# Routing weights of the first chunk spread unit by unit, chunks issued as units land, second sequence's weights stored later, k projected before they are turned

### What is the reference?

```
logits = xn @ gate_w.T;  scores = sigmoid(logits);  choice = scores + bias
groups = the 2 of 4 groups of experts with the largest sum of their best two
idx    = the 8 best experts within them
w      = scores[idx] / sum * 2.5
ffn    = sum_e w_e * down_e(silu(gate_e xn) * up_e xn) + shared(xn)
out    = x + attention(xn) @ Wo.T + bo + ffn
```

### Which lines change?

- On TensorE, at step 19, the projection of k (and values, where due) of the second sequence now stands before the turning of the routing weights instead of behind it.
- On SyncE, the two stores of turned weights are parted: the first sequence's is issued and waited for; the second's is issued behind the first chunk's spreading, and is waited for only before that sequence's first chunk is spread.
- The first chunk is spread unit by unit: four transfers of 128 KB instead of two of 256 KB. The first unit has a semaphore of its own, on which GpSimd's first weighing waits.
- Chunk 1 is issued when the first unit has landed, chunk 2 when the rest of chunk 0 has, chunk 3 when chunk 1 has. Before, chunks 1 and 2 were issued when chunk 0 had landed, and chunk 3 when chunk 2 had.

```diff
--- before.py
+++ after.py
@@ -207,7 +207,7 @@
         zeroed = sem("zeroed")
         has_var, has_rstd, has_xn, has_hi, has_raw, has_xt = sem("has_var"), sem("has_rstd"), sem("has_xn"), sem("has_hi"), sem("has_raw"), sem("has_xt")
         step, has_w_row = sem("step"), sem("has_w_row")
-        wt_out, spread_in = sem("wt_out"), [sem(f"spread_in{n}") for n in range(SPREAD_RING)]
+        wt_out, first_spread_in, spread_in = [sem(f"wt_out{b}") for b in range(B)], sem("first_spread_in"), [sem(f"spread_in{n}") for n in range(SPREAD_RING)]
         gate_full, gate_free, up_full = sem("gate_full"), sem("gate_free"), sem("up_full")
         hidden_full, weighted = sem("hidden_full"), sem("weighted")
         summed = sem("summed")
@@ -315,9 +315,22 @@
 
                     sp.wait_ge(weighted, (c - SPREAD_RING + 1) * CHUNK)
                 b, first = c * CHUNK // PAIRS, c * CHUNK % PAIRS * 2
+                if first == 0:
+                    sp.wait_ge(wt_out[b], 16)
                 rows = dram["wt"][b, first:first + 2 * CHUNK, :].rearrange("(i half) s -> half i s", half=2)
                 for half in range(2):
                     sp.dma_start(spread[half * I:(half + 1) * I, c % SPREAD_RING, :, :], rows[half].unsqueeze(0).to_broadcast([I, CHUNK, S])).then_inc(spread_in[c % SPREAD_RING], 16)
+
+            def spread_first():
+
+                sp.wait_ge(wt_out[0], 16)
+                rows = dram["wt"][0, 0:2 * CHUNK, :].rearrange("(i half) s -> half i s", half=2)
+                for i in range(CHUNK):
+                    for half in range(2):
+                        sp.dma_start(spread[half * I:(half + 1) * I, 0, i, :], rows[half, i:i + 1, :].to_broadcast([I, S])).then_inc(spread_in[0] if i else first_spread_in, 16)
+
+            def send_weights(b):
+                sp.dma_start(dram["wt"][b].rearrange("e (t p) -> t e p", t=TILES), wt[:, b, :]).then_inc(wt_out[b], 16)
 
             def fill_rows(n):
 
@@ -330,15 +343,17 @@
             for k, weighing in STEPS:
                 if k == SPREAD_AT:
                     sp.wait_ge(misc_free, MISC_FREE["wt", 0])
-                    for b in range(B):
-                        sp.dma_start(dram["wt"][b].rearrange("e (t p) -> t e p", t=TILES), wt[:, b, :]).then_inc(wt_out, 16)
-                    sp.wait_ge(wt_out, B * 16)
-
+                    send_weights(0)
                     sp.wait_ge(w_split, 2 * len(W_CHUNKS))
-                    for sent in range(SPREAD_RING):
-                        if sent in (1, 3):
-
-                            sp.wait_ge(spread_in[sent - 1], 32)
+                    spread_first()
+                    for b in range(1, B):
+                        send_weights(b)
+                    for sent in range(1, SPREAD_RING):
+
+                        if sent == 1:
+                            sp.wait_ge(first_spread_in, 32)
+                        else:
+                            sp.wait_ge(spread_in[sent - 2], 32)
                         spread_weights(sent)
                     sent = SPREAD_RING
                 for w in weighing:
@@ -389,7 +404,10 @@
                 r = routed_before(k)
                 c = r // CHUNK
                 pool.wait_ge(hidden_full, k + 1)
-                pool.wait_ge(spread_in[c % SPREAD_RING], (c // SPREAD_RING + 1) * 32)
+                if r == 0:
+                    pool.wait_ge(first_spread_in, 32)
+                else:
+                    pool.wait_ge(spread_in[c % SPREAD_RING], (c // SPREAD_RING + 1) * 32)
                 slot = hidden[:, place(k), :]
                 pool.tensor_tensor(slot, slot, spread[:, c % SPREAD_RING, r % CHUNK, :], ALU.mult).then_inc(weighted, 1)
 
@@ -1218,14 +1236,14 @@
                     transpose_inputs(1)
                 if k in LOGITS:
                     logits(LOGITS.index(k))
-                if k == SPREAD_AT:
-                    transpose_weights()
                 for b in range(B):
                     for w in range(2):
                         if k == QK_AT[b][w]:
                             project_qk(b, w)
                     if k == VALUES_AT[b]:
                         project_values(b)
+                if k == SPREAD_AT:
+                    transpose_weights()
                 if k in MAXIMA_AT:
                     if k == MAXIMA_AT[0]:
                         pe.wait_ge(fixed_in, B * 16)
```

### What does the profiler show before the change?

One profiled execution on the slowest core, in us unless ns is written; L12 is line 12 of the kernel. 1 busy time (PEld: TensorE's weight loads), 2 busy tenths in 40 slices (PEclk: granted clock), 3 DMA queues, 4 the chain that ended last, 5 costly groups with the idle time before them and its releaser, 6 DMA issues.

```text
span 179.2 us, 2787 instructions; the slowest of 8 cores (177.6 to 179.2 us)
## 1 busy us (share of the span) xinstructions
PE 172.1 (96%) x922; PEld 113.4 (63%) x922; DVE 120.7 (67%) x246; ACT 102.3 (57%) x204; POOL 95.4 (53%) x105
## 2 busy tenths in 40 slices
PE   5999999998999799999999999999999999999993
PEld 2386887885876366656556465655666565758683
DVE  0787888799375444949663898988888897742011
ACT  3368846533554111442525879787879788858520
POOL 3253202200234779999981698988878767420000
DMA  5798960284147389997778200000000000002002
GB/s 132 211 280 159 325 123 0 52 205 94 31 117 189 98 218 254 247 226 196 213 207 210 62 0 0 4 0 0 0 5 0 0 0 4 0 0 61 1 2 59
DMA packets 11814, 17.85 MB, mean 100 GB/s; under 512 B 2008, under 2 KB 5464, under 8 KB 11608
## 3 DMA queue, kind: packets, MB, share of 16 engines
q1 hardware_dynamic: 11432, 16.50, 35.8%
q0 software_dynamic: 96, 1.05, 2.9%
q10 hardware_dynamic: 272, 0.13, 0.2%
HBM read 13.87 MB, written 0.66 MB: 81 GB/s over the span
## 4 chain that ended last, share of the span: by engine, by line
PE 75%; DMA 11%; DVE 6%; SPq 4%; POOL 1%; issue 1%; ACT 1%; DVEq 0%; POOLq 0%
PE sums_ps L1070 11%; PE score_pair L1130 10%; PE quad L1109 10%; PE sums_ps L1157 10%; DMA raw<-wt_rows 5%; PE quad L992 5%; PE quad L994 5%; PE quad L993 5%; DMA raw<-in_wu 5%; PE quad L1079 4%; PE quad L1098 4%; PE misc_ps L988 2%; DMA wt_rows<-wt 1%; POOL hidden L394 1%; DVE hidden L786 1%; PE score_pair L1093 1%
## 5 line engine op out<-in xcount | busy, mean ns | idle before, releaser
L592 ACT ACTIVATE hidden<-score_pair 128x512 f32<-128x512 f32 x77 | 43.3, 598 | 19.1 <-PE score_pair L1130 14.5
L394 POOL TENSOR_TENSOR hidden<-hidden,raw 128x512 f32<-128x512 f32 x32 | 40.8, 1303 | 10.1 <-DMA raw<-wt_rows 6.2
L486 ACT ACTIVATE hidden<-quad 128x512 f32<-128x512 f32 x34 | 19.9, 599 | 30.1 <-PE quad L994 25.6
L831 DVE TENSOR_REDUCE parts<-quad 128x4 f32<-128x1024 f32 x28 | 33.6, 1219 | 2.7 <-PE quad L1109 2.3
L1130 PE MATMUL score_pair<-gate_up,kq_rows 120*128 120x512 f32 (+1 forms) x77 | 30.5, 441 | 0.1
L786 DVE TENSOR_TENSOR hidden<-quad,hidden 128x512 f32<-128x512 f32 x34 | 23.1, 687 | 9.0 <-ACT hidden L486 4.8
L992 PE MATMUL quad<-xt_hi,gate_up 128*128 128x512 f32 x66 | 28.0, 425 | 0.3 <-DVE hidden L786 0.2
L423 POOL TENSOR_TENSOR gate_up<-kq_rows,const 128x512 fp32r<-128x512 f32 x24 | 24.4, 1037 | 4.6 <-PE quad L1098 4.6
L1070 PE MATMUL sums_ps<-hidden,wd 128*128 128x512 f32 x52 | 25.3, 596 | 1.3 <-POOL hidden L394 1.2
L994 PE MATMUL quad<-xt_lo,gate_up 128*128 128x512 f32 x66 | 26.0, 394 | 0.0
L993 PE MATMUL quad<-xt_hi,gate_up 128*128 128x512 f32 x66 | 26.0, 394 | 0.0
(11 more groups left out here) (156 smaller groups left out, 215.3 us busy)
## 6 DMA issues: line engine op xcount, KB each, us to landing
raw<-wt_rows SPq DMA_DIRECT2D x32, 256.0 KB, 4.5
kq_rows<-kq_split SPq DMA_DIRECT2D x24, 128.0 KB, 2.4
wd<-in_wd SPq DMA_DIRECT2D x1, 1088.0 KB, 6.7
kq_rows<-in_fixed POOLq DMA_DIRECT2D x2, 512.0 KB, 6.9
raw<-in_wg SPq DMA_DIRECT2D x3, 256.0 KB, 5.4
raw<-in_wu SPq DMA_DIRECT2D x3, 256.0 KB, 8.3
x_rows<-in_x SPq DMA_DIRECT2D x1, 256.0 KB, 5.2
out<-result SPq DMA_DIRECT2D x1, 256.0 KB, 3.8
```

The lines of the kernel that those rows point to most:

```text
L394: pool.tensor_tensor(slot, slot, spread[:, c % SPREAD_RING, r % CHUNK, :], ALU.mult).then_inc(weighted, 1)
L592: act.activation(weights[kb][:, :, qb * P:(qb + 1) * P], bank("score", n, p).rearrange("p (j q) -> p j q", j=PER), ACT.Exp).then_inc(score ...
L831: V.tensor_reduce(out[:, (4, 5, 3, None, 2)[r], :], ps.rearrange("p i (j k) -> p j i k", j=PER), AX.XY, ALU.max, negate=True).then_inc(don ...
```

### How fast was the old version?

| | us |
|---|---|
| timed runs: 182.12, 182.9, 201.25; median | 182.9 |
| the profiled execution's own time | 180.99 |
| its span (slowest core, core 3) | 179.2 |
| spans of the eight cores | 177.6 to 179.2 |
| TensorE busy | 172.1 (96%) |
| VectorE busy | 120.7 (67%) |
| ScalarE busy | 102.3 (57%) |
| GpSimd busy | 95.4 (53%) |

### What happened to the run time?

New time over old: 0.9886, so faster.

The kernel after takes 180.15 us (median; 179.84 to 180.22), the one before 182.51 us (median, with one more run than in the table above). The ratio is 0.9886, 95% interval 0.9836 to 0.9935: faster by about 1.1%, within the predicted range and on the predicted side. Some executions of every kernel are a few per cent longer, with a lower granted clock on the cores that are late; the ratios leave them out, the medians in us do not.

The account below looks back on a forecast made before the run. TensorE, 96% busy, was taken to set the pace. Gains of 0.5, 1.4 and 0.3 us less 0.2 make 2.0 us: from about 182.5 to about 180.7 us, stated as 180.9 for losses on other cores, range 179.6 to 182.6.

Parts of the forecast that it names:

- TensorE sets the pace: From about 44 to 62 us TensorE is 96% busy, with two waits worth a number, 1.2 and 0.5 us.
- TensorE wins 1.4 us in front of its down matmuls and 0.3 us among them: Before the matmul at 60.80 us, 1.4 us lost; about 0.3 us more between second and third of four; both to be won.
- the estimated landing at 56.5 to 57.5 us: Chunk 1, issued perhaps 2 us earlier than at 53.27 us, lands at 56.5 to 57.5 us instead of 59.4.
- chunk 1 would share the queues with less of chunk 2: In the spreading, chunk 1 leaves earlier and shares the queues with less of chunk 2; no separate size given.
- projecting k ahead of the turn wins 0.5 us: Three matmuls projecting k of the second sequence fill the 0.5 us in which TensorE waited for the routing weights.
- 0.2 us reappear because the turn comes later: Turning the routing weights behind the projection of k comes perhaps 0.2 us later; this is taken off the gain.
- the sum: Gains on TensorE's path of 0.5, 1.4 and 0.3 us, less 0.2 us that reappears: 2.0 us.
- The strongest way to the other side: Queue crowded, chunk 1 or 3 lands later, TensorE waits 1 us more for GpSimd: 183.6 us; slower was given 0.03.

### Why was the prediction right in its time, and where its steps were not?

The main cause of the measured gain of 1.1% is the earlier issue of the second chunk of broadcast routing weights, chunk 1. TensorE stood still for GpSimd's weighing of that chunk's first unit on all eight cores before (waits of 0.5 to 1.2 us), and afterwards on one of eight. Counted from the making of the routing weights, the chunk was issued on the other seven at 7.8 to 8.1 us instead of 9.5 to 9.8 us, and GpSimd began it at 12.7 to 13.9 us instead of 14.9 to 15.8 us. Of the 1.54 us by which it was issued earlier on average over eight cores, 0.45 us came from waiting for one store instead of two, and 1.09 us from waiting for the first unit instead of the whole chunk. With the old rule for issuing chunks put back and everything else of the change kept, the gain was gone: ratio 1.0034 to the kernel before (0.9994 to 1.0074), and waits of 0.4 to 2.1 us for weighing stood on all eight cores again.

- **That TensorE sets the pace and that what it waits less reaches the end: held.** On seven cores TensorE was 1.0 to 1.8 us earlier behind its third group of down matmuls, and the last instruction was earlier by the same order: the mean of the spans fell by 1.18 us.
- **That TensorE wins 1.4 us in front of its down matmuls and 0.3 us among them, once the second chunk lands sooner: right in kind, and nearly in size on the core it was read from.** Between the second and third group of down matmuls TensorE had needed 4.4 to 5.2 us and then needed 3.8 us on seven cores. On the core of the profile that is 1.4 us; measured from the mean of the eight before it is 0.95 us: the profiled core was the worst of eight. Inside the third group 0.47 us were won, against the 0.3 us predicted. GpSimd began the chunk at 55.93 us on that core, sooner than the estimated landing at 56.5 to 57.5 us.
- **That chunk 1 would share the queues with less of chunk 2: this did not happen.** Chunk 2 was issued 1.3 us behind chunk 1 before the change, and 1.3 to 1.6 us behind it after, on seven cores. Chunk 1's transfer took 4.8 us instead of 6.1 us on the core that was profiled before, but 5.36 us instead of 5.56 us on average over eight. What carried the gain is that it left earlier.
- **That projecting k ahead of the turn wins 0.5 us: this step failed.** TensorE was 0.7 us ahead at its first down matmul (8.44 us instead of 9.15 us after the weights were made) and had lost it all at the second group (11.94 us against 11.88 us). It now waited 0.5 us for VectorE to set k apart. Three VectorE operations there took 2.28 us instead of 1.27 us, because GpSimd, which now had its first unit at 8 us instead of 9.7 us, weighed at the same time. Holding GpSimd's first weighing back until VectorE had finished brought them back to 1.27 us and took TensorE's wait away on all eight cores. The Trainium skill says in "SBUF — State Buffer", section "Who interferes with whom", that a VectorE tensor_scalar in its two-port mode and a GpSimd instruction take the same pair of SBUF ports, and that whichever starts first keeps it for its whole instruction. The traces agree: the three operations took 1.27 us alone, 2.28 us in the kernel after and 3.30 us with the turn put ahead, in steps of 1.0 us, beside GpSimd instructions of 1.3 us; the mode itself stands in no trace.
- **The new order still counts, for a reason that the prediction did not have.** By itself it showed no gain (0.9995 of the kernel before, 0.9959 to 1.0032): TensorE came 0.7 us earlier and waited longer for the same chunk. With the new spreading but the old order the kernel was at 0.9966 (0.9941 to 0.9991), with TensorE waiting 1.5 us for k on all cores. The order lets ScalarE and GpSimd finish splitting k, and VectorE begin setting it apart, 0.7 us sooner, so that one GpSimd operation fell upon it on seven of eight cores and none on the eighth, instead of two on all eight. In another execution of the same kernel it was two on two of the cores. With the old order and GpSimd's first weighing held back as well, that wait was gone on all eight cores, and the kernel was at 0.9816 (0.9765 to 0.9867), beside 0.9873 (0.9819 to 0.9926) for the kernel after on the same chip. So the earlier issue without the collision needs no new order.
- **That 0.2 us reappear because the turn comes later: too small a term, in the wrong place.** The turn itself came only 0.07 us later (0.55 us instead of 0.48 us after the making of the weights began). What came back was 0.7 us through VectorE. And the new order had a cost that the sum left out: with the new spreading, the first chunk was issued 4.1 to 4.6 us after the making of the weights in every kernel that projects k first, and at 3.9 us in both that turn the weights first. Why is open.
- **That the time came out within the range owes something to luck.** The sum said 2.0 us, and the core it was read from was 1.8 us earlier behind the third group, since its errors cancelled in part: the order lost 0.07 us instead of winning 0.3 us, and the down matmuls won 1.9 us instead of 1.7 us. Over the eight cores it was 1.15 us earlier there. Taken off 182.5 us, a sum of 2.0 us gives 180.5 us and not the 180.7 us that the prediction wrote. The traces explain less than the timed runs show: the median fell by 2.4 us, from 182.51 to 180.15 us, but the profiled executions lie at 180.99 and 180.22 us, and the mean span fell by 1.18 us. The profiled execution before was faster than each of its four timed ones (181.51 us at the least), whose granted clocks are not on record. On a second chip, with mean granted clocks of 0.988 before and 0.989 after, the ratio was 0.9873 and the mean span fell by 1.5 us. So the gain is there at like clocks; what the rest of the 2.4 us is made of stays open.
- **The strongest way to the other side was that the smaller transfers and the second store crowd the queue, chunk 1 lands late and TensorE waits longer: this outcome came on one core in eight, and its cause is not shown.** There the first unit landed 1.0 to 1.3 us later than on the others, chunk 1 was begun at 15.67 us, within the range of before, and TensorE waited 1.9 us. That core was the slowest, so that in the profiled execution the span of the slowest core fell by 0.7 us while the mean fell by 1.18 us. The wait was longer than the 0.8 us of this core before because TensorE came there 0.7 us earlier and GpSimd began 0.4 us later: the third group stood at 16.99 us, 0.35 us later than on this core before, though no later than the 17.09 us of the slowest core before. The second store was issued at 6.9 us there, as on three cores that were not late, so nothing shows that it crowded the queue.

Left open: why the same transfers take from 4.8 to 6.4 us on different cores of one execution. Their time varied in every kernel, and no run took the cause apart. Nor did a run part the unit-by-unit spreading from the later second store; the shares of 0.45 and 1.09 us are read from traces. Chunk 1 sent alone once the whole of chunk 0 has landed was not tried.

### What carries over to other kernels?

When one engine's wait ends at a transfer, ask what the transfer was issued with: here the needed chunk went out behind a wait for a larger piece than the first consumer needed, and behind a store of the other sequence's weights that nobody needed yet. When work on GpSimd is moved earlier, lay it over VectorE's timeline at its new place; a collision there cost VectorE 1.0 us each, more than the 0.7 us that the order on TensorE had won. And read a wait on all cores before pricing it: the slowest core's 1.2 us was the largest of eight between 0.5 and 1.2 us.

### What did the runs show of the hardware?

VectorE and GpSimd did not slow each other gradually but in whole steps: the same three tensor_scalar operations of 128x512 took 1.27, 2.28 or 3.30 us, depending on how many GpSimd operations fell upon them. The three themselves cost GpSimd something too: its first weighing took up to 1.57 us instead of 1.28 us when one of them was under way. A landing some 0.4 us earlier (7.6 us instead of 8.0 to 8.1 us after the weights were made) made the difference between cores of one execution that waited 0.5 to 0.6 us for VectorE and cores that waited 1.6 us, so here an earlier transfer made TensorE later, by 1.0 us at its next group of down matmuls.
